# Second context attention: reciprocals in the step of their own scores, low parts of two weights in quarters; last feed-forward: the split of the experts' weights moved to ScalarE and VectorE

## The chip, the cores and the metric

One core of one Trainium2 chip. The metric is the device time of one execution in microseconds (us), the median of several. The engines named below are TensorE (PE; its weight loads are listed as PEld), VectorE (DVE), ScalarE (ACT), GpSimd (POOL) and SyncE (SP), which issues the DMAs.

## The reference, cut to what matters

Six blocks follow one another on `x` of 8 batches x 64 rows x 256 features. The two that the change touches are the fourth and the sixth.

```
# fourth block, L1_xattn: 64 queries against 256 context rows, 16 heads of 16 features
q = einsum('bsd,hdk->bhsk', layernorm(x), Wq) + bq;  k, v likewise from ctx_1024
scores = where(mask == 0, -1e9, q k^T / sqrt(16))
x = x + (softmax(scores) v) @ Wo + bo

# sixth block, L1_ffn: 8 experts of 512 hidden features and 4 that pass the input on, best 2 of 12
logits = einsum('btd,ed->bte', z, gate_w) + expert_bias        # z = layernorm(x)
w = softmax over the best two, 0 elsewhere
h = silu(einsum('btd,efd->btef', z, w1));  y = einsum('btef,edf->bted', h, w2)
x = x + einsum('bte,bted->btd', w[..., :8], y) + sum(w[..., 8:]) * z
```

The fifth block (`L1_attn`, causal self-attention with 16 heads) stands between the two.

## The kernel before, in words

Each engine runs a list of instructions written out by hand; semaphores tie them together. `job_order()` lists the jobs that write PSUM in TensorE's order. Job number n uses bank n modulo 8: `claim` waits until the bank is free, `finished` until a job is written, `written` until its result was taken out.

*Second context attention* (names with `d`). The outer loop runs over step i, the batch; within it s = 0 to 3 is a group of four of the 16 heads, in two halves of 256 columns. TensorE (`second_attention`, L681 on) in step i: for the pair s = 0, 1 it transposes the probabilities of batch i-1 (`turned_pair`, matmuls on L623), scores batch i (`scores_pair`, L697), then computes the keys of batch i+1 (L542) and the outputs of batch i-2 (`pv`, L711); for the pair s = 2, 3 it transposes, scores, and computes the values (L589). VectorE in step i, for each s: `masked` adds the mask, takes the maximum (L1677) and negates it (L1682, tile `nmx`); `invert` takes the reciprocal of the sums (L1690, tile `rinv`) of the group *before*; `transposed` copies the transposed probabilities out of PSUM (L1697); after s = 1, `attended` (L1617, L1620) picks the diagonal blocks of the outputs. ScalarE computes the exponentials (L1124) with their sums, scales the second half of the even groups (`scale_last`, L1156) and evicts keys and values. POOL scales the other six halves of a batch (`scale`, L2138), builds the block diagonal of later queries (`pair_diagonal`, L2129), and after batches 2 and 4 computes the low part of one weight matrix of the next block (`low_part`, L2154).

High and low parts: some matrices are held as the sum of two numbers of type fp32r, `high = round(raw)` and `low = raw - high`, and a product is three matmuls (`split_matmul`, L561). The high parts of the query and key weights of the fifth block are cast by VectorE at the ends of steps 1 and 2 (`high_part`, L1726).

*Last feed-forward* (names with `f`). For expert e TensorE computes four chunks of the first layer over all 512 rows (24 matmuls of 512 columns, operands in `f_w1`), then the second layer of expert e-1 (48 matmuls of 256 columns). ScalarE applies silu to each chunk (L1381) and rounds it (L1383); VectorE subtracts for the low part (`low_hidden`, L2037) and adds the weighted outputs to `X` (L2079). The weights of an expert, 128 x 2048 numbers, land in one of two tiles `f_raw` and are split into one of three pairs `f_split`, in the tiles KQV, CTX and RB: VectorE casts (`split_weights`, L1450, waiting for the DMA and for the second layer of expert e-3) and POOL subtracts (L2171, at the end of its program). The load of expert e waits for the low part of expert e-2. TensorE waits for the low part of expert e before its first layer. Expert 0's subtraction is VectorE's own (L2005). VectorE calls `split_weights` for expert 1 between the outputs of the fifth block, for expert 2 behind `low_hidden(0)`, and for expert e+2 behind the sums of expert e-1.

Of the kernel before, what the change touches and what calls it, by code (L numbers as in the profile page):

```python
# [47 lines left out]
ALU = mybir.AluOpType  # L48
# [10 lines left out]
NE = 8  # L59
# [208 lines left out]
def _build(nc, A, out, ctx):  # L268
# [252 lines left out]
    def _(pe):  # L521
# [157 lines left out]
        def second_attention():  # L679

            def turned_pair(b, s0):  # L681
                for s in (s0, s0 + 1):
                    pe.wait_ge(S("d_scaled"), 4 * b + s + 1)
                    if s == s0:
                        pe.wait_ge(S("d_scaled_act"), 2 * b + s // 2 + 1)
                    turned_probs(("dPT", b, s), PR[:, s, :])
# [224 lines left out]
        def project(n, h, chunks):  # L911
            w, i = (e_wq, 0) if n == "eq" else (e_wk, 1)
            written(pe, ("eT", h))
            pe.wait_ge(S("e_w_low"), i + 1)
            for f in chunks:
                ps = claim(pe, (n, h, f)).rearrange("p (c n) -> p c n", c=2)
                for c in range(2):
                    out_at = slice((2 * f + c) * P, (2 * f + c + 1) * P)
                    for k in range(2):
                        ins = split_matmul(ps[:, c, :], lambda a: w[a][:, k, out_at],  # L920
                                           lambda b: x_split[b][:, k, half[h]], k == 0, k == 1)
                ins.then_inc(filled((n, h, f)), 1)
# [147 lines left out]
    def _(act):  # L1070
# [88 lines left out]
        def second_attention():  # L1159
            for b in range(NB):  # L1160
                for s in range(4):
                    act.wait_ge(S("d_max"), 4 * b + s + 1)
                    if b >= 2:
                        act.wait_ge(S("d_rinv"), 4 * (b - 1))
                    exponentials(b, 4, s, PR[:, s, :], s).then_inc(S("d_p"), 1)
                    if s == 1:
                        scale_last(b, 0)
                        if b + 1 < NB:
                            keys("d", "xk_b", b + 1)
                    if s == 3:  # L1170
                        scale_last(b, 2)
                        values_of("d", b)

        TABLE = "natural_log_exp_and_others"
# [195 lines left out]
        gate_input(1)  # L1370
        act.preload_act_table_set("silu_and_others")
        for e in range(NE):
            if e == 1:
                act.wait_ge(S("f_gap"), 1)
                act.activation(sm[:, 0:4], sm[:, 0:4], ACT.Exp).then_inc(S("f_exp"), 1)
            for f in range(4):
                ps = finished(act, ("f1", e, f))
                if e >= 2:
# [4 lines left out]
                act.activation(f_hid[e % 2][0][:, f, :], f_act[e % 2][:, f, :], ACT.Copy)\  # L1383
                   .then_inc(S("f_high"), 1)


    @block.vector
    def _(dve):
# [55 lines left out]

        def split_weights(e):

            dve.wait_ge(S(f"ld_f{e % 2}"), 16 * (e // 2 + 1))
            if e >= 3:
                finished(dve, ("f2", e - 3, 1))
            dve.tensor_copy(f_split[e % 3][0], f_raw[e % 2]).then_inc(S("f_w_high"), 1)  # L1450


# [216 lines left out]
        def second_attention():  # L1669
# [29 lines left out]
            for i in range(NB + 2):  # L1699
                for s in range(4):  # L1700
                    if i < NB:
                        masked(i, s)
                    if i < NB and s > 0:
                        invert(i, s - 1)
                    if s == 0 and 0 < i <= NB:
                        invert(i - 1, 3)
                    if 0 < i <= NB:
                        transposed(i - 1, s)
                    if s == 1 and i > 1:
                        attended("d", i - 2, 14, "xv_b")  # L1710
# [291 lines left out]
        low_stream(1)  # L2002
        split_weights(0)
        dve.wait_ge(S("f_w_high"), 1)
        dve.tensor_tensor(f_split[0][1], f_raw[0], f_split[0][0], ALU.subtract).then_inc(S("f_w_low"), 1)  # L2005
        biased(0)
# [34 lines left out]
        norm_half(0, "f_z")  # L2041
        split_weights(1)
        low_outputs(3)
# [9 lines left out]
        low_hidden(0)  # L2053
        split_weights(2)
        dve.wait_ge(S("ld_iota12"), 16)
# [14 lines left out]
        for e in range(1, NE + 1):  # L2070
            if e < NE:
                if e >= 2:
                    finished(dve, ("f2", e - 2, 1))
                low_hidden(e)
            for h in range(NH):
                name = ("f2", e - 1, h)
# [6 lines left out]
                written(dve, name)  # L2083
            if e + 2 < NE:
                split_weights(e + 2)


    @block.gpsimd
    def _(pool):
# [29 lines left out]
        def second_attention():  # L2119
# [13 lines left out]
            def scale(b, s):  # L2133

                pool.wait_ge(S("d_rinv"), 4 * b + s + 1)
                for pr in range(1 + s % 2):
                    at = PR[:, s, pr * 256:(pr + 1) * 256]
# [5 lines left out]
            for b in range(NB):  # L2143
                for s in range(4):
                    scale(b, s)
                    if s == 2 and b + 2 < NB:
                        pair_diagonal(b + 2)
                if b in (2, 4):
                    low_part((b - 2) // 2)

        def low_part(i):

            pool.wait_ge(S("e_w_high"), i + 1)
            pool.tensor_tensor(e_low[i], e_raw[i], e_high[i], ALU.subtract).then_inc(S("e_w_low"), 1)  # L2154

# [12 lines left out]
        second_attention()  # L2168
        for e in range(1, NE):
            pool.wait_ge(S("f_w_high"), e + 1)  # L2170
            pool.tensor_tensor(f_split[e % 3][1], f_raw[e % 2], f_split[e % 3][0], ALU.subtract)\  # L2171
                .then_inc(S("f_w_low"), 1)

# [97 lines left out]
```

## Time and profile before

| | value |
|---|---|
| median of 3 runs | 607.93 us (607.91 to 609.98) |
| the profiled execution's own time | 604.65 us |
| its span | 602.5 us |
| busy PE / DVE / ACT / POOL | 532.8 (88%) / 442.8 (73%) / 278.7 (46%) / 146.5 (24%) |
| chain that ended last, by engine | PE 62%, DVE 20%, POOL 6%, ACT 6%, issue 3%, DMA 2% |
| mean granted TensorE clock | 0.936 |

The span runs from the first to the last instruction of the profiled execution; its own time is 2.15 us more. A row of a timeline gives the start in us, the duration, the engine, the line of the kernel, the operation with its output and input tiles, and in brackets how long the engine had been idle before it and which instruction ended that. A row with x8 joins eight instructions in a row. The chain of waits is followed back from the last instruction to whatever released each step.

### The profile page before, as it was taken

How to read it: one execution, taken by the hardware profiler on the slowest of the kernel's cores; microseconds unless marked ns; L12 is line 12 of the kernel's file. 1: busy time of each engine (PE TensorE's matmuls, PEld its weight loads, DVE VectorE, ACT ScalarE, POOL GpSimd, SP SyncE). 2: the span in 40 equal slices, each digit the busy share in tenths (PEclk: the TensorE clock that was granted, in tenths of full speed). 3: DMA queues.
4: the chain of work that ended last, by engine and by line, in shares of the span. 5: the costliest groups of instructions: out<-in, count | busy, mean ns of one | idle time of the engine just before them, and what ended most of it. 6: DMA issues, size and time to landing. Idle time of an engine off the chain costs nothing.

```text
span 602.5 us, 12473 instructions
## 1 busy us (share of the span) xinstructions
PE 532.8 (88%) x4922; PEld 449.7 (75%) x4922; DVE 442.8 (73%) x1183; ACT 278.7 (46%) x581; POOL 146.5 (24%) x131
## 2 busy tenths in 40 slices
PE   5699999899898968998997898798899968989997
PEld 4578888688675757887786575566789869879987
DVE  3888788879774875566975786767886965998763
ACT  3346665442255774663313664643335214824350
POOL 0235544310010100000001785944000020344330
PEclk9969999699799997889999997988899979989999
DMA  8940000000020003000009000000020001122101
GB/s 280 415 174 2 2 2 2 3 1 0 2 71 1 2 2 89 2 1 2 2 1 407 12 1 2 0 1 2 2 72 1 3 1 71 71 71 86 54 1 36
DMA packets 8393, 29.34 MB, mean 49 GB/s; under 512 B 1808, under 2 KB 3472, under 8 KB 6032
## 3 DMA queue, kind: packets, MB, share of 16 engines
q1 hardware_dynamic: 8336, 28.55, 13.0%
q8 instruction: 40, 0.66, 0.4%
q14 instruction: 17, 0.14, 0.1%
HBM read 28.02 MB, written 0.52 MB: 47 GB/s over the span
## 4 chain that ended last, share of the span: by engine, by line
PE 62%; DVE 20%; POOL 6%; ACT 6%; issue 3%; DMA 2%; SPq 1%; DVEq 0%; ACTq 0%
PE psum L561 18%; PE psum L542 13%; PE psum L603 7%; DVE RC L1549 4%; PE psum L573 4%; POOL PR L2138 4%; PE psum L623 3%; PE psum L589 3%; PE psum L697 2%; PE psum L552 2%; PE psum L650 2%; DMA RA<-in_q_w 2%; ACT RC L1104 2%; PE psum L636 2%; POOL RC_r L2154 1%
## 5 line engine op out<-in xcount | busy, mean ns | idle before, releaser
L1104 ACT ACTIVATE RC<-BIG,nbias 128x2048 bf16<-128x2048 uint16 x31 | 62.0, 2000 | 29.4 <-DVE nbias L1497 25.8
L1549 DVE TENSOR_SCALAR RC<-BIG,cand 128x2048 bf16<-128x2048 uint16 x93 | 67.0, 776 | 0.0
L573 PEld LDWEIGHTS psum<-onesb,RC 128*128 128x128 bf16 x1488 | 43.4, 97 | 17.5 <-issue 9.7
L2138 POOL TENSOR_SCALAR PR<-PR,rinv 128x256 f32<-128x256 f32 x48 | 45.5, 962 | 34.2 <-DVE rinv L1690 34.1
L573 PE MATMUL psum<-onesb,RC 128*128 128x1 bf16 x1488 | 45.6, 164 | 8.9 <-DVE RC L1549 7.0
L1124 ACT ACTIVATE PR<-PR,nmx 128x256 f32<-128x256 f32 x64 | 32.0, 501 | 41.1 <-DVE nmx L1682 41.1
L2037 DVE TENSOR_TENSOR BIG_r<-RC,BIG_r 128x512 fp32r<-128x512 f32 x32 | 40.6, 1311 | 8.2 <-ACT BIG_r L1383 8.1
L2110 POOL TENSOR_SCALAR PR<-PR,rinv 128x256 f32<-128x256 f32 x32 | 33.1, 1047 | 49.2 <-DVE rinv L1639 49.2
L623 PE MATMUL psum<-ident,PR 128*128 128x128 f32 x192 | 30.8, 292 | 12.7 <-POOL PR L2138 12.7
L1677 DVE CUSTOM_DVE_ANT_0 PR<-psum,RB,rany 128x256 f32<-128x256 f32 x64 | 28.2, 478 | 17.5 <-PE psum L697 17.5
L623 PEld LDWEIGHTS psum<-ident,PR 128*128 128x128 f32 x192 | 23.7, 149 | 19.9 <-POOL PR L2138 16.3
L1381 ACT ACTIVATE RC<-psum 128x512 f32<-128x512 f32 x32 | 19.1, 596 | 37.8 <-PE psum L561 36.1
L542 PE MATMUL psum<-CTX,RA 128*128 128x256 f32 x128 | 35.9, 430 | 0.0
L2171 POOL TENSOR_TENSOR CTX_r<-RA,CTX_r 128x2048 fp32r<-128x2048 f32 x3 | 14.2, 4721 | 88.6 <-DVE CTX_r L1450 88.6
L542 PE MATMUL psum<-FT,RC 128*128 128x256 f32 x128 | 31.6, 401 | 3.6 <-DVE RC L1590 2.2
L542 PE MATMUL psum<-FT,RA 128*128 128x256 f32 x112 | 28.5, 409 | 5.7 <-ACT FT L1093 5.7
L2129 POOL TENSOR_TENSOR KQV<-FV,hmask 128x128 f32<-128x128 f32 x16 | 6.0, 399 | 112.4 <-DVE FV L1752 112.4
L589 PE MATMUL psum<-RA,CTX 128*128 128x256 f32 x128 | 32.7, 401 | 0.0
L603 PE MATMUL psum<-RC,BIG 128*128 128x256 f32 x128 | 31.2, 398 | 0.0
L542 PEld LDWEIGHTS psum<-CTX,RA 128*128 128x128 f32 x128 | 26.2, 214 | 6.6 <-issue 3.0
L542 PEld LDWEIGHTS psum<-FT,RC 128*128 128x128 f32 x128 | 24.5, 197 | 8.8 <-DVE RC L1590 3.6
L1086 ACT ACTIVATE lnv<-mv,eps 128x2 f32<-128x2 f32 x20 | 5.9, 293 | 54.1 <-DVE mv L1406 51.0
(275 smaller groups left out, 1344.5 us busy)
## 6 DMA issues: line engine op xcount, KB each, us to landing
RA<-in_fw SPq DMA_DIRECT2D x8, 1024.0 KB, 4.8
RC<-in_ffn_w SPq DMA_DIRECT2D x2, 1024.0 KB, 11.5
RA<-in_lin_w SPq DMA_DIRECT2D x2, 1024.0 KB, 18.3
CTX<-in_ctx SPq DMA_DIRECT2D x1, 1792.0 KB, 16.1
rows<-in_rows SPq DMA_DIRECT2D x1, 1674.0 KB, 6.9
RB<-in_mask SPq DMA_DIRECT2D x2, 512.0 KB, 6.0
RC<-in_eq_w SPq DMA_DIRECT2D x1, 1024.0 KB, 4.8
RC<-in_ek_w SPq DMA_DIRECT2D x1, 1024.0 KB, 6.9
```

Of the source, the lines that this page charges most:

```text
L542: ins = pe.matmul(ps[:, c, :], w[:, k, (c0 + c) * P:(c0 + c + 1) * P], src[:, k, tok], start=(k == 0), stop=(k == 1))
L561: ins = pe.matmul(dst, lhs(a), rhs(b), start=(first and n == 0), stop=(last and n == 2))
L573: ins = pe.matmul(ps[:, q:q + 1], smask[:, q, i * P:(i + 1) * P], onesb[:], start=(i == 0), stop=(i == 15))
L589: ins = pe.matmul(ps[:, kt, :], CTX[:, k, at:at + P], wv[:, k, :], start=(k == 0), stop=(k == 1))
L603: ins = pe.matmul(ps[:, j, :], hid[:, k, at:at + P], w2[:, k, :], start=(k == 0), stop=(k == 2 * n_f - 1))
L623: ins = pe.transpose(ps[:, i * P:(i + 1) * P], src[:, i * P:(i + 1) * P], ident[:])
L1104: act.activation(smask[:, 0, :], KEY[:, 0, :], ACT.Sign, bias=nbias[:], accum_out=signs[:])\
L1124: ins = act.activation(PR[:, r, pr * 256:(pr + 1) * 256], src[:, pr * 256:(pr + 1) * 256], ACT.Exp, bias=nmx[:, b % 2, j:j + 1], accum_out ...
L1549: dve.tensor_scalar(smask[:, q, :], key(q, phase), cand[:, q:q + 1], None, ALU.is_lt)\
L2037: dve.tensor_tensor(f_hid[e % 2][1][:, f, :], f_act[e % 2][:, f, :], f_hid[e % 2][0][:, f, :], ALU.subtract).then_inc(S("f_low"), 1)
L2110: ins = pool.tensor_scalar(at, at, rinv[:, b % 2, 2 * s + pr:2 * s + pr + 1], None, ALU.mult)
L2138: ins = pool.tensor_scalar(at, at, rinv[:, b % 2, 2 * s + pr:2 * s + pr + 1], None, ALU.mult)
```

## The change

In the second context attention TensorE's wait for ScalarE's scaled half moves from the first to the second group of a pair. ScalarE scales the second half of the odd groups, behind the keys and behind the values, and POOL both halves of the even groups and the first half of the odd ones. VectorE takes both reciprocals of a pair inside the pair: `invert(i, s-1)` and `invert(i, s)` at odd s. POOL's two subtractions of 2048 columns become eight of 512: those of the query weights behind group 1 of batches 2 to 5, those of the key weights behind group 3 of batches 4 to 7; TensorE waits for 4 and 8 signals instead of 1 and 2.

In the last feed-forward ScalarE rounds the weights of expert e+2 behind its chunks of expert e (VectorE still rounds experts 0 and 1), and VectorE subtracts for the low part, behind `low_hidden(e)`; POOL's loop is gone.

```diff
 turned_pair (TensorE)
-                    if s == s0:
+                    if s > s0:
                         pe.wait_ge(S("d_scaled_act"), 2 * b + s // 2 + 1)
 project (TensorE)
-            pe.wait_ge(S("e_w_low"), i + 1)
+            pe.wait_ge(S("e_w_low"), 4 * (i + 1))
 second_attention (ScalarE)
                     if s == 1:
-                        scale_last(b, 0)
                         if b + 1 < NB:
                             keys("d", "xk_b", b + 1)
+                        scale_last(b, 1)
                     if s == 3:
-                        scale_last(b, 2)
                         values_of("d", b)
+                        scale_last(b, 3)
 last feed-forward (ScalarE)
+        def round_weights(e):
+            act.wait_ge(S(f"ld_f{e % 2}"), 16 * (e // 2 + 1))
+            if e >= 3:
+                finished(act, ("f2", e - 3, 1))
+            act.activation(f_split[e % 3][0], f_raw[e % 2], ACT.Copy).then_inc(S("f_w_high"), 1)
...
+            if e + 2 < NE:
+                round_weights(e + 2)
 last feed-forward (VectorE)
-        def split_weights(e):
+        def round_weights(e):
             dve.wait_ge(S(f"ld_f{e % 2}"), 16 * (e // 2 + 1))
-            if e >= 3:
-                finished(dve, ("f2", e - 3, 1))
             dve.tensor_copy(f_split[e % 3][0], f_raw[e % 2]).then_inc(S("f_w_high"), 1)
+        def low_weights(e):
+            dve.wait_ge(S("f_w_high"), e + 1)
+            dve.tensor_tensor(f_split[e % 3][1], f_raw[e % 2], f_split[e % 3][0], ALU.subtract)\
+               .then_inc(S("f_w_low"), 1)
 second_attention (VectorE)
                     if i < NB:
                         masked(i, s)
-                    if i < NB and s > 0:
-                        invert(i, s - 1)
-                    if s == 0 and 0 < i <= NB:
-                        invert(i - 1, 3)
+                        if s % 2:
+                            invert(i, s - 1)
                     if 0 < i <= NB:
                         transposed(i - 1, s)
+                    if i < NB and s % 2:
+                        invert(i, s)
 program of VectorE
-        split_weights(1)
+        round_weights(1)
+        low_weights(1)
...
         low_hidden(0)
-        split_weights(2)
+        low_weights(2)
...
                 low_hidden(e)
+                if e + 2 < NE:
+                    low_weights(e + 2)
...
-            if e + 2 < NE:
-                split_weights(e + 2)
 second_attention (POOL)
-                for pr in range(1 + s % 2):
+                for pr in range(2 - s % 2):
...
-                if b in (2, 4):
-                    low_part((b - 2) // 2)
+                    if s == 1 and 2 <= b < 6:
+                        low_part(0, b - 2)
+                    if s == 3 and 4 <= b:
+                        low_part(1, b - 4)
...
-        def low_part(i):
+        def low_part(i, q):
             pool.wait_ge(S("e_w_high"), i + 1)
-            pool.tensor_tensor(e_low[i], e_raw[i], e_high[i], ALU.subtract).then_inc(S("e_w_low"), 1)
+            at = slice(512 * q, 512 * q + 512)
+            pool.tensor_tensor(e_low[i][:, at], e_raw[i][:, at], e_high[i][:, at], ALU.subtract)\
+                .then_inc(S("e_w_low"), 1)
 program of POOL
-        for e in range(1, NE):
-            pool.wait_ge(S("f_w_high"), e + 1)
-            pool.tensor_tensor(f_split[e % 3][1], f_raw[e % 2], f_split[e % 3][0], ALU.subtract)\
-                .then_inc(S("f_w_low"), 1)
```

## Rows read from the trace of the kernel before

**Rows 1.** Page, part 2: granted TensorE clock in 40 slices, tenths of full speed.
```profile
PEclk9969999699799997889999997988899979989999
```

**Rows 2.** Chain of waits, last feed-forward: start us, us, engine, tile, line.
```profile
513.10 0.64 ACT BIG_r L1383
...
530.15 4.95 POOL KQV_r L2171
```

**Rows 3.** Timeline, TensorE, second attention: start, us, instruction, [idle before <-releaser].
```profile
333.78 1.13 PE L697 MATMUL psum<-KQV 32*128 32x256 f32 x8
...
343.57 1.13 PE L697 MATMUL psum<-KQV 32*128 32x256 f32 x8
...
346.56 1.08 PE L711 MATMUL psum<-PT,KQV 128*32 128x128 f32 x32
347.57 1.09 PE L623 MATMUL psum<-ident,PR 128*128 128x128 f32 x8
...
353.53 1.13 PE L697 MATMUL psum<-KQV 32*128 32x256 f32 x8
...
403.70 1.13 PE L697 MATMUL psum<-KQV 32*128 32x256 f32 x8
...
418.87 3.72 PE L552 MATMUL psum<-RA,FT 128*128 128x256 f32 x16
```

**Rows 4.** Timelines of VectorE, ScalarE and POOL in one step of it.
```profile
348.11 0.59 DVE L1617 TENSOR_SCALAR FT<-psum,hmask,cols 128x64 f32<-128x64 f32 x2
...
349.76 0.48 DVE L1677 CUSTOM_DVE_ANT_0 PR<-psum,RB,rany 128x256 f32<-128x256 f32 x1 [0.68 <-PE psum L697]
...
350.80 0.17 DVE L1690 RECIPROCAL rinv<-sums 128x2 f32<-128x2 f32 x1
...
351.47 0.47 DVE L1677 CUSTOM_DVE_ANT_0 PR<-psum,RB,rany 128x256 f32<-128x256 f32 x1
...
352.39 0.17 DVE L1682 TENSOR_SCALAR nmx<-rmx 128x2 f32<-128x2 f32 x1
...
351.80 0.18 ACT L1124 ACTIVATION_READ_ACCUMULATOR PR<-PR,nmx 128x1 f32 x1
...
351.06 1.83 POOL L2138 TENSOR_SCALAR PR<-PR,rinv 128x256 f32<-128x256 f32 x2 [2.33 <-DVE rinv L1690]
```

**Rows 5.** Windows: busy us per engine (instructions), granted clock, DMA.
```profile
366.00:372.00 6.00, 6.00 (x28) 3.96 (x32) 3.50 (x14) 2.51 (x10) 3.38 (x5) 0.50 0.00 1
```

**Rows 6.** Timelines of POOL and VectorE around the first POOL subtraction.
```profile
354.63 0.76 POOL L2129 TENSOR_TENSOR KQV<-FV,hmask 128x128 f32<-128x128 f32 x2
...
357.79 4.53 POOL L2154 TENSOR_TENSOR RC_r<-RC,BIG_r 128x2048 fp32r<-128x2048 f32 x1
...
353.17 1.25 DVE L1726 CAST RB_r<-RC 128x2048 fp32r<-128x2048 f32 x1
...
360.65 1.70 DVE L1682 TENSOR_SCALAR nmx<-rmx 128x2 f32<-128x2 f32 x1
```

**Rows 7.** Timelines of TensorE and VectorE, last feed-forward.
```profile
527.16 6.02 PE L561 MATMUL psum<-CTX_r,BIG_r 128*128 128x256 f32 x48 [0.61 <-DVE BIG_r L2037]
535.14 0.50 PE L561 MATMUL psum<-FV_r,KQV_r 128*128 128x512 f32 x1 [1.96 <-POOL KQV_r L2171]
...
542.37 5.92 PE L561 MATMUL psum<-RB_r,BIG_r 128*128 128x256 f32 x48
...
553.59 5.92 PE L561 MATMUL psum<-KQV_r,BIG_r 128*128 128x256 f32 x48
...
515.92 4.40 DVE L2059 TENSOR_TENSOR sm<-sm 128x4 f32<-128x4 f32 x1
...
524.61 2.50 DVE L2037 TENSOR_TENSOR BIG_r<-RC,BIG_r 128x512 fp32r<-128x512 f32 x4
```

**Rows 8.** Groups by line: busy us, mean ns of one.
```profile
L2001 DVE TENSOR_TENSOR RC_r<-RC,CTX_r 128x2048 fp32r<-128x2048 f32 x1 | 2.3, 2293 | 0.0
...
L1256 ACT ACTIVATE PT<-RC 128x2048 f32<-128x2048 f32 x1 | 1.9, 1904 | 0.0
```

More of the change, by code:

```diff
@@ L2002, in _ @@
         low_stream(1)
-        split_weights(0)
-        dve.wait_ge(S("f_w_high"), 1)
-        dve.tensor_tensor(f_split[0][1], f_raw[0], f_split[0][0], ALU.subtract).then_inc(S("f_w_low"), 1)
+        round_weights(0)
+        low_weights(0)
         biased(0)
```

## The prediction

> **What bounds the kernel now.** The page comes first, and on it the line of TensorE's clock: six slices of the second half stand below 9, so the clock falls for short stretches and the rest runs at or near the full 2.4 GHz [rows 1]. Next is the chain of waits in order of time. In the last feed-forward it holds one POOL instruction of 4.95 us, the low parts of expert 3's weights, which TensorE waited for [rows 2]. The timelines by engine then show two places.
>
> *Second context attention.* The reader should see TensorE's order: scores of a pair of groups, keys, outputs, turned probabilities, scores of the second pair, values. I call the start of the scores of batch 1's first pair S(1); it is at 333.78 us, S(2) at 343.57, S(3) at 353.53, S(7) at 403.70, and the output projection that ends the stage at 418.87 [rows 3]. A batch costs TensorE, from the distances between these starts, 2.99 (scores and keys, 343.57 to 346.56) + 1.01 (outputs) + 1.0 (turning a pair; its row says 1.09 with the drain) = 5.0 us, and a second half of scores and values (as many matmuls of the same kinds, 2.99) and turning 1.0 = 4.0 us: 9.0 us in all. The steps take 9.8 to 10.0 us at first, and 50.2 us for the four from S(3) to S(7), 12.5 each. So TensorE is waiting, and in places its clock is at half as well: the granted clock from 366 to 372 is 0.50, the 1.2 GHz level [rows 5].
>
> What it waits for is a loop. A group is scored, masked by VectorE (first masking 1.16 us after the scores' start), then VectorE takes the reciprocals of the *previous* group, POOL scales two halves (1.83 us), TensorE turns them and only then computes the next scores. From [rows 4]: 1.16 + 1.04 (mask and negated maximum, 349.76 to 350.80) + 0.26 (reciprocal to POOL) + 1.83 + about 0.6 (turning one group) = 4.9 us for half a batch, which is the 9.8 seen. Twice a POOL subtraction of 4.53 us stands in this loop as well [rows 6].
>
> *Last feed-forward.* A full expert costs 11.22 us (542.37 to 553.59). From the second layer of expert 1 (527.16) to that of expert 2 (542.37) it is 15.21 us, and 0.61 us of waiting stand in front. TensorE waits 1.96 us at 535.14 for POOL's low parts and then runs below the full clock for a while [rows 7].
>
> **The change part by part.**
>
> *Reciprocals in their own step.* Group s+1's reciprocal no longer stands behind the masking of the next pair, so the loop of 4.9 us is cut. The new loop runs over a whole batch. Take the start of a pair's first masking as 0 on VectorE. Maximum at 0.92, copy of turned probabilities from about 1.1, second masking at 1.71 less the reciprocal that moves away (0.08 apart from its neighbours), so 1.63; its end and the first reciprocal at 2.7; the copy to 3.4; the second reciprocal waits for ScalarE's two exponentials, which end 2.22 us after the start of a masking (349.76 to 351.98), so 3.9. A pair takes VectorE 4.0 us; the attended columns (348.11 and the op behind it) add 1.0 once a batch [rows 4]. So VectorE needs 4.0 + 1.0 + 4.0 = 9.0 us a batch, against TensorE's 9.0. The wait that goes on TensorE is replaced by a near tie of two engines.
>
> Is the latency covered? POOL scales the first group's two halves from 2.95 to 4.8 and one half of the second to 5.7 (in the second pair 6.5, with the 0.76 us of building the next queries' diagonal between [rows 6]). TensorE gets to that pair's turning about 7 us after it finished its scores, 5.9 us after VectorE's 0; with a lag of VectorE under about 1 us nothing waits. ScalarE's half of the second group comes behind the eviction of the keys, which starts at 3.9; even with 1 us for each of the two it is done by 5.9, when TensorE asks: hidden.
>
> *Which half is scaled where.* POOL's six halves a batch stay six, and ScalarE's two stay two: 0. Its cover is the 5.5 + 0.8 us of POOL in 9.0.
>
> *High parts* (VectorE cast, 1.25 us, at the ends of steps 1 and 2) are not moved, but VectorE has no spare time for them now: 2 x 1.25 = 2.5 us on the path instead of 0 to 2.5. I take 2.5.
>
> *Low parts in quarters.* 4.53 us become 4 x 1.13, twice. POOL has room for 2.3 us in a batch of 9.0 (6.3 + 2.3 = 8.6), so its own delay goes. The price is on VectorE. While POOL ran the long subtraction from 357.79 to 362.32, VectorE's negated maximum, normally 0.17 us (352.39), took 1.70 from 360.65 and ended at 362.35, with POOL; the maskings and copies around it kept their length [rows 4, 6]. In the new order POOL's quarter begins at 5.7 of the first pair and ends at 6.8, and the next pair's maximum comes at 5.0 + 0.92 = 5.9: it meets the quarter and waits 0.9. The quarter behind the second pair (6.5 to 7.6, that is 2.5 to 3.6 of the next pair) meets a maximum at 2.55 to 2.8: 0.8. The two products of the diagonal, 0.38 us each, meet a maximum once a batch, about 0.25; no row shows that pair together, so its bounds are 0 and 0.7. Bounds for a quarter are 0 (it falls between two maxima, which are 1.7 to 3.3 us apart) and its full 1.13. I take the values from the positions, 0.9, 0.8 and 0.25.
>
> The Trainium skill, "SBUF — State Buffer", section "Who interferes with whom", says that the port pair shared by VectorE and GpSimd goes to one instruction until it ends. The 1.70 us row agrees. The same section names every GpSimd instruction for a VectorE tensor_scalar in a two-port mode; the maximum at 352.39, inside POOL's scaling of 351.06 to 352.89, took 0.17 us and was not held. By the rule each maximum that meets a scaling would lose up to 0.9 us; by the row, nothing. I go by the row.
>
> Sum for the stage, on VectorE from the masking behind S(1) at 334.9 to the one behind S(7): 6 x 9.0 = 54.0, high parts 2.5, quarters of the first matrix in batches 2 to 5 4 x 0.9 = 3.6, quarters of the second met by then 2 x 0.8 = 1.6, diagonals 6 x 0.25 = 1.5: 63.2 us, so 398.1. From there 0.8 for one more quarter, 5.0 + 2.7 + 0.3 to the last pair's scaling, 2.75 of POOL, 0.9 turning, 0.8 copy, 1.1 outputs = 14.3: the projection starts at 412.4 instead of 418.87. **Gain 6.5 us**, with bounds: no held maximum gives 5.2 + 1.5 + 0.8 more, 14.0; every quarter and diagonal at its full price (8 x 1.13 + 6 x 0.7 for 7.5) leaves about 1.
>
> *Feed-forward: rounding on ScalarE, low parts on VectorE.* Removed: POOL's 4.95 us per expert, VectorE's cast of 1.2, and the time for which POOL holds VectorE (a 128x4 product took 4.40 us at 515.92). Added: ScalarE 1.90 per expert (nearest row: absolute values, 128x2048), VectorE 2.29 (the same subtraction in the attention before) [rows 7, 8]. Bounds for ScalarE's are 1.2 (VectorE's cast) and 2.3.
>
> Expert 2: ScalarE rounds when its copies of expert 0 end, 513.74 to 515.6 [rows 2], VectorE subtracts to 518.0, needed at 520.9. The chain of small ops that ended at 524.61 then ends about 522.9, and VectorE's low parts of expert 1 (2.5 us) at 525.4, before TensorE wants them at about 526.5: the 0.61 goes. ScalarE starts expert 1 1.9 us later, and its last piece is out at 523.1. Expert 3: rounding to 525.0, subtraction to 527.7; needed at 532.2, cover 4.5 us. The roundings after that start when the second layer of three experts back has been read, which is when TensorE begins a first layer, and end 1.9 us into it. VectorE waits there with its sums queued behind, and subtracts to 4.2 us; TensorE asks for these weights 11.2 us after that start, 7 us later. Of 11.22 us VectorE then needs 2.5 for its low parts of the hidden layer, 2.3 here and its four sums, with POOL's blocking gone. The DMA of the next raw weights goes out at VectorE's signal, earlier than at POOL's. So 15.21 becomes 11.22, and the 0.61 goes: **gain 4.6 us**, bounds 1.96 (only the wait named in the row) and 4.6. Expert 1's subtraction, 2.29 behind its cast near 492, lies in VectorE's idle time before the third tile's outputs: 0.
>
> Total 6.5 + 4.6 = 11.1 us. The profiled execution took 604.65 us (span 602.5 and 2.15 around it), so it would take 593.5; the median of the three runs stands 3.3 above it, at 607.93, so **596.8** there.
>
> **The rivals.**
>
> *Quarters fall between maxima* (0.20). For: two maxima are up to 3.3 us apart and a shift of 1 us frees them; against: POOL's start hangs on VectorE's own reciprocal, so the distance repeats. Gain 14.0 + 4.6: 589.3.
>
> *The wait changes hands* (0.22): VectorE now waits for exponentials of its own step, 0.5 us in each pair, and every small wait adds to an engine without slack; the attention gains 0 to 3 and only the experts gain. For: 9.0 against 9.0 us. Against: even at full prices about 1 us is left. 607.9 - 4.6 - 1 = 602.3, 600 to 603.5.
>
> *Half clock* (0.08), on the other side. A stretch like 366 to 372 runs 6 us at 1.2 GHz and loses 3.0 [rows 5]; what stood before it was the 4.53 us subtraction and the waits on both sides of it [rows 6]. If each of six batches, whose idle time I put at 1 to 2 us, brought one on, 6 x 3.0 = 18 us come on top of my sum: 614.8. It decides from four stretches on (11.1 / 3.0). Against: the steps from S(1) to S(3) idle 0.8 and 1.0 us (9.8 and 10.0 against 9.0), and their slices, the 23rd and 24th, keep a 9 in the clock's line [rows 1].
>
> *Not what it says.* That the experts' new chain makes TensorE wait as long as POOL did needs 4.5 us of cover used up; I count it in the second rival.
>
> **How the numbers follow.** Forecast 0.50 at 596.8, own range 593 to 600. The range of 8 in 10 takes most of the first two rivals and leaves the half clock out: 587 to 604. This kernel can tell about 0.5% (3 us) from no change. Faster by more: all but the last rival and a corner of the second, 0.90; within 0.04; slower 0.06.
>
> **What would show it.** Starts of the scores about 10 us apart, 9.0 if quarters are free; no 4.5 us POOL instruction from 350 to 420; maxima of 1 us beside POOL's quarters; POOL silent in the experts, each expert 11.2 us from the first on, and no clock below 1.00 there. I am wrong if VectorE idles in the attention while steps are over 10 us, if new stretches at half clock appear, or if TensorE waits for the low weights of experts 2 to 7.

## The result and the profile after

Four timed executions of the changed kernel took 601.79 us in the median (598.48 to 602.25), four of the kernel before 607.92 (602.7 to 609.98): ratio 0.9898, 95% interval 0.9855 to 0.9941, or 6.1 us less. Timed a second time on another occasion, the same two kernels gave 596.49 and 608.22 us, ratio 0.980 (0.971 to 0.989), 11.7 us less. The forecast was 596.8 us. Both intervals lie under 1; why two measurements of one kernel differ by 5 us is explained below only in part. One of the changed kernel's four executions on the second occasion (602.28 us), like four of ten of "attention alone" and two of four of "quarters that wait" in the table below, counts as slow, over 1.5% above the fastest of its kernel: the ratios leave such executions out, the medians do not.

The profile page of the changed kernel: span, busy shares, engines on the chain of waits.

```profile
span 600.1 us, 12479 instructions
...
PE 533.2 (89%) x4922; PEld 452.6 (75%) x4922; DVE 429.9 (72%) x1184; ACT 288.3 (48%) x587; POOL 113.8 (19%) x130
...
PE 63%; DVE 24%; ACT 7%; issue 5%; POOL 0%; DMA 0%; SPq 0%; DVEq 0%; ACTq 0%
```

POOL, which was on 6% of the chain, is on none of it. The span is only 2.4 us shorter. To see why, I cut both executions at TensorE instructions that both have: S(1), the start of the scores of batch 1 in the second context attention, the output projection that ends that stage, and the second layers of experts 0 and 7.

| stretch | before | after | difference |
|---|---|---|---|
| start to S(1), code unchanged | 333.78 | 342.97 | +9.19 |
| S(1) to the projection | 85.09 | 77.17 | -7.92 |
| projection to second layer of expert 0, code nearly unchanged | 96.30 | 97.33 | +1.03 |
| second layer of expert 0 to that of expert 7 | 77.83 | 73.07 | -4.76 |

TensorE's timeline of the second attention after the change; line L697 is the scores, L711 the outputs of a batch, L552 the projection; what ended an engine's idle time stands in brackets (answering [rows 3]).

```profile
342.97 1.13 PE L697 MATMUL psum<-KQV 32*128 32x256 f32 x8
...
361.30 1.13 PE L697 MATMUL psum<-KQV 32*128 32x256 f32 x8 [0.16 <-DVE BIG L1710]
...
368.31 1.13 PE L697 MATMUL psum<-KQV 32*128 32x256 f32 x8 [0.90 <-DVE PT L1710]
...
374.00 1.99 PE L542 MATMUL psum<-CTX,RA 128*128 128x256 f32 x8 [0.51 <-DVE PT L1710]
...
389.09 1.13 PE L697 MATMUL psum<-KQV 32*128 32x256 f32 x8 [0.91 <-DVE PT L1710]
...
403.62 1.13 PE L697 MATMUL psum<-KQV 32*128 32x256 f32 x8
...
414.19 1.08 PE L711 MATMUL psum<-PT,KQV 128*32 128x128 f32 x32 [2.52 <-DVE PT L1710]
...
420.14 4.79 PE L552 MATMUL psum<-RA,FT 128*128 128x256 f32 x16
```

The starts of the first pairs of scores are at 342.97, 350.88, 361.30, 372.35, 382.51, 393.18 and 403.62: steps of 7.9, 10.4, 11.1, 10.2, 10.7 and 10.4 us, where before they grew from 9.8 to 13.1. From batch 2 on TensorE waited for VectorE's copy on L1710, which frees a PSUM bank: 0.90 and 0.91 us ahead of the second pair's scores (368.31, 389.09), 0.51 ahead of the keys (374.00), 0.9 to 1.6 us in a batch. The last two rows are the end of the stage: 2.52 us of idle time before the outputs of batch 6, and a projection that takes 4.79 us instead of 3.72.

VectorE's negated maximum (L1695, L1682 before) and what POOL did at that moment (answering [rows 6]): three maxima that were held, one that was not, and the POOL instructions that held them.

```profile
356.20 0.17 DVE L1695 TENSOR_SCALAR nmx<-rmx 128x2 f32<-128x2 f32 x1
...
359.51 1.05 DVE L1695 TENSOR_SCALAR nmx<-rmx 128x2 f32<-128x2 f32 x1
...
375.54 0.45 DVE L1695 TENSOR_SCALAR nmx<-rmx 128x2 f32<-128x2 f32 x1
...
387.58 0.72 DVE L1695 TENSOR_SCALAR nmx<-rmx 128x2 f32<-128x2 f32 x1
...
359.26 1.27 POOL L2170 TENSOR_TENSOR RC_r<-RC,BIG_r 128x512 fp32r<-128x512 f32 x1
...
375.20 0.76 POOL L2142 TENSOR_TENSOR KQV<-FV,hmask 128x128 f32<-128x128 f32 x2
...
386.99 1.28 POOL L2170 TENSOR_TENSOR RC_r<-RC,RB_r 128x512 fp32r<-128x512 f32 x1
```

The maximum normally takes 0.17 us. It took 1.05 us beside a quarter from 359.26 to 360.53, 0.45 beside the two products for the queries' diagonal, and 0.72 beside a quarter of the second matrix that had started earlier. What the maxima up to S(7) took beyond 0.17 us each adds up to 5.7 us; VectorE waits behind each of them.

The experts, TensorE, VectorE and ScalarE (answering [rows 7, 8]):

```profile
517.47 5.92 PE L561 MATMUL psum<-KQV_r,BIG_r 128*128 128x256 f32 x48
...
528.69 5.92 PE L561 MATMUL psum<-CTX_r,BIG_r 128*128 128x256 f32 x48
...
590.54 5.92 PE L561 MATMUL psum<-CTX_r,BIG_r 128*128 128x256 f32 x48
...
517.87 2.29 DVE L1462 TENSOR_TENSOR RB_r<-RA,RB_r 128x2048 fp32r<-128x2048 f32 x1 [1.11 <-ACT RB_r L1377]
...
520.49 0.16 DVE L2072 TENSOR_TENSOR sm<-sm 128x4 f32<-128x4 f32 x1
...
524.94 2.50 DVE L2049 TENSOR_TENSOR BIG_r<-RC,BIG_r 128x512 fp32r<-128x512 f32 x4
527.35 2.28 DVE L1462 TENSOR_TENSOR KQV_r<-RA,KQV_r 128x2048 fp32r<-128x2048 f32 x1
...
515.94 1.90 ACT L1377 ACTIVATE RB_r<-RA 128x2048 fp32r<-128x2048 f32 x1
```

From the second layer of expert 0 on no row of TensorE has a bracket, and each expert takes 11.22 us. ScalarE's rounding takes 1.90 us, VectorE's subtraction 2.29, and the 128x4 product that POOL had held for 4.40 us takes 0.16 (520.49).

What is left is the stretch ahead of S(1). The windows up to S(1), the kernel before first, then the changed one with a window at the end of its attention; the granted clock is the number after POOL's count, the third from the end.

```profile
0.00:333.78 333.78, 293.67 (x2790) 242.47 (x2791) 241.48 (x761) 163.40 (x315) 57.91 (x66) 0.93 0.18 66
```

```profile
0.00:342.97 342.97, 301.59 (x2790) 248.66 (x2790) 241.70 (x761) 163.05 (x314) 56.94 (x66) 0.91 0.18 65
...
410.00:420.00 10.00, 6.38 (x84) 4.79 (x82) 7.25 (x23) 3.10 (x11) 4.92 (x6) 0.78 0.01 2
```

The mean granted clock up to the same instruction was 0.93 before and 0.91 after. As an estimate from these rows, 7% of 333.78 us and 9% of 342.97 us are 23 and 31 us of full speed that were not granted, a difference of 8 us, so most of the 9.2. At the end of the attention the clock was 0.78: part of that window was at the 1.2 GHz level, and so the projection ran its 16 matmuls slower (+1.0 us).

### The profile page after: what moved, and what is told of

It reads as the page before. It is cut to its first block, busy times and chain, and to the rows that moved or that the text cites. A ratio compares the mean times of both kernels' runs of the same rounds, so it can differ in the third digit from the quotient of the medians.

```text
span 600.1 us, 12479 instructions
## 1 busy us (share of the span) xinstructions
PE 533.2 (89%) x4922; PEld 452.6 (75%) x4922; DVE 429.9 (72%) x1184; ACT 288.3 (48%) x587; POOL 113.8 (19%) x130
## 3 DMA queue, kind: packets, MB, share of 16 engines
q1 hardware_dynamic: 8336, 28.55, 13.1%
## 4 chain that ended last, share of the span: by engine, by line
PE 63%; DVE 24%; ACT 7%; issue 5%; POOL 0%; DMA 0%; SPq 0%; DVEq 0%; ACTq 0%
PE psum L561 22%; PE psum L542 13%; PE psum L603 7%; DVE PR L1690 4%; DVE RC L1562 4%; PE psum L573 4%; PE psum L552 3%; PE psum L589 2%; PE psum L650 2%; ACT PR L1124 2%; PE psum L636 2%; PE psum L772 1%; ACT RC L1104 1%; DVE FT L1630 1%; PE psum L533 1%
## 5 line engine op out<-in xcount | busy, mean ns | idle before, releaser
L542 PE MATMUL psum<-FT,RA 128*128 128x256 f32 x112 | 32.2, 447 | 5.7 <-ACT FT L1093 5.7
L542 PE MATMUL psum<-CTX,RA 128*128 128x256 f32 x128 | 33.8, 410 | 2.0 <-DVE PT L1710 1.0
L542 PEld LDWEIGHTS psum<-FT,RA 128*128 128x128 f32 x112 | 24.3, 225 | 11.0 <-ACT FT L1093 7.2
L589 PE MATMUL psum<-RA,CTX 128*128 128x256 f32 x128 | 31.3, 387 | 0.2 <-DVE PT L1710 0.2
L542 PEld LDWEIGHTS psum<-CTX,RA 128*128 128x128 f32 x128 | 24.8, 203 | 7.8 <-DVE PT L1710 2.2
L623 PE MATMUL psum<-ident,PR 128*128 128x128 f32 x192 | 29.3, 287 | 1.4 <-POOL PR L2151 1.4
L561 PE MATMUL psum<-RB_r,BIG_r 128*128 128x256 f32 x160 | 26.4, 298 | 3.9 <-DVE BIG_r L1998 3.9
L589 PEld LDWEIGHTS psum<-RA,CTX 128*128 128x128 f32 x128 | 24.0, 192 | 6.0 <-issue 2.0
```

Source lines behind the costliest of these rows:

```text
L542: ins = pe.matmul(ps[:, c, :], w[:, k, (c0 + c) * P:(c0 + c + 1) * P], src[:, k, tok], start=(k == 0), stop=(k == 1))
L561: ins = pe.matmul(dst, lhs(a), rhs(b), start=(first and n == 0), stop=(last and n == 2))
L589: ins = pe.matmul(ps[:, kt, :], CTX[:, k, at:at + P], wv[:, k, :], start=(k == 0), stop=(k == 1))
L623: ins = pe.transpose(ps[:, i * P:(i + 1) * P], src[:, i * P:(i + 1) * P], ident[:])
```

## The experiments

Twelve runs followed: the two kernels again and ten edits of them, each profiled and timed. This table has the stretches of each profile, cut at the same instructions, and the median with the ratio to the kernel before (runs of the same occasion, 95% interval where there is one).

| kernel | S(1) at | steps from S(1) to S(7) | attention | experts | median | ratio |
|---|---|---|---|---|---|---|
| before, again | 338.4 | 9.8 9.9 12.1 13.2 12.6 12.3 | 85.1 | 77.8 | 608.9 | 1.000 (0.996 to 1.005) |
| after, again | 343.3 | 7.9 10.4 11.1 10.2 10.7 10.4 | 77.2 | 73.1 | 596.5 | 0.980 (0.971 to 0.989) |
| attention alone | 337.4 | 7.9 10.4 11.1 10.1 10.7 10.4 | 77.1 | 77.8 | 602.2 | 0.987 (0.982 to 0.992) |
| experts alone | 333.5 | 9.8 10.0 12.2 13.1 12.6 12.3 | 85.1 | 73.1 | 602.8 | 0.993 (0.989 to 0.997) |
| maximum by tensor_reduce | 343.2 | 7.9 9.9 10.2 9.0 9.0 9.0 | 71.4 | 73.1 | 592.3 | 0.974 (0.968 to 0.981) |
| quarters that wait | 338.3 | 7.9 10.2 10.2 9.3 9.3 9.3 | 71.7 | 73.1 | 592.7 | none |
| whole subtractions | 335.2 | 7.9 10.2 17.2 8.9 15.7 8.9 | 85.3 | 73.1 | 601.2 | 0.991 (0.987 to 0.994) |
| tensor_reduce, early high parts | 337.7 | 7.9 8.9 8.9 8.9 9.0 9.0 | 68.7 | 73.1 | 587.3 | 0.969 (0.962 to 0.977) |
| the same, pairs masked together | 340.4 | 8.6 9.4 9.5 9.5 9.5 9.5 | 70.5 | 73.1 | 589.7 | 0.971 (0.968 to 0.974) |
| old order, with quarters | 334.7 | 9.8 9.9 10.6 9.9 9.9 9.9 | 75.5 | 73.1 | 592.0 | 0.975 (0.971 to 0.978) |
| whole, tensor_reduce | 339.9 | 7.9 9.9 12.6 8.9 11.5 8.9 | 74.8 | 73.1 | 596.7 | 0.981 (0.977 to 0.986) |
| old order, tensor_reduce, early high parts | 338.0 | 9.8 9.9 10.0 9.9 9.9 9.9 | 74.7 | 73.1 | 593.2 | 0.976 (0.970 to 0.982) |

**Where did the unchanged part lose 9 us?** The two kernels once more, without an edit.

> The kernel before, once more. Theory 1 (the part ahead of the second context attention, whose code is the same, takes different times from one execution to the next, by where TensorE's half-clock stretches fall): the start of the scores of batch 1, 333.8 us in the first profile, falls anywhere from 333 to 344 us; attention from there to the output projection 85 us, time 602 to 610. Theory 2 (the change itself slows the part ahead by about 9 us, by the place of its code or by the start): it stands at 334 us within 1.5 us again.

> The changed kernel, once more. Theory 1: the start of the scores of batch 1, 343.0 us in the first profile, falls anywhere from 333 to 344; from it to the output projection 77 us, and 73.1 us from the second layer of expert 0 to that of expert 7, both within 1.5 us. Theory 2: it stands at 343 us within 1.5 us, as in every kernel that has the change.

The kernel before reached S(1) at 338.4 us this time, 4.6 later than in its first profile; the changed one at 343.3, as late as at first. In eleven of the fourteen profiles the code ahead of S(1) is the same but for VectorE's order in the attention's first steps (the three with early high parts move two casts there). The four of these with the old order stand at 333.5 to 338.4 us, the seven with the new order at 335.2 to 343.3. So Theory 2, a fixed 9 us for the change, falls: the kernel before varies by 4.6 us by itself, and a kernel with the new order came in at 335.2. The stretches that follow repeat to 0.1 us. That the change leaves the stretch alone is not shown, though. The two groups average 335.1 and 340.0 us, and the changed kernel's eight timed executions average 598.9 us, 8.8 less than the 607.7 of twenty-nine of the kernel before, where the later stretches give 11.7. A later start goes with a lower mean clock up to S(1) in the profiles of the two kernels: 0.93 at 333.8 us, 0.92 at 338.4 (the kernel before, again), 0.91 at 343.0. What sets the half clock off, and whether the change has a part in it, stays open.

**Each part alone.** The attention part with the old split of the experts' weights:

```diff
@@ VectorE, last feed-forward: as before
-                if e + 2 < NE:
-                    low_weights(e + 2)
+            if e + 2 < NE:
+                round_weights(e + 2)      # with its wait for ("f2", e - 3, 1)
@@ POOL: its loop over the experts is back; ScalarE rounds nothing
```

> The changed attention with the old split of the experts' weights. Theory 1: attention 77 us from the scores of batch 1 to the projection, experts 77.8 us, 7 us faster than before on the median. Rival (the attention's gain is an accident of the clock): attention 80 to 85 us, time within 3 us of before.

Attention 77.1, experts 77.8 us. TensorE among the experts, with the two waits of the kernel before:

```profile
523.88 6.01 PE L561 MATMUL psum<-CTX_r,BIG_r 128*128 128x256 f32 x48 [0.62 <-DVE BIG_r L2043]
531.86 0.50 PE L561 MATMUL psum<-FV_r,KQV_r 128*128 128x512 f32 x1 [1.97 <-POOL KQV_r L2181]
...
539.03 5.92 PE L561 MATMUL psum<-RB_r,BIG_r 128*128 128x256 f32 x48
```

The 0.62 us for VectorE and 1.97 us for POOL are back, and from 531.86 the first layer of expert 3 takes 7.17 us. The median is 6.1 us under that of the kernel before, 7.9 by the stretch.

The experts' part with the old attention:

```diff
@@ the attention: order of the reciprocals, choice of the halves and both POOL subtractions as before
```

> The old attention with the new split of the experts' weights. Theory 1: attention 85 us, experts 73.1 us, 4.7 us faster than before. Rival (what TensorE saves among the experts is given back as half clock or at the end): under 2 us faster.

Attention 85.1, experts 73.1 us: 4.8 us less there, 5.5 in the median. The rival (given back, under 2 us faster) falls by the stretch and the median, though the interval of the ratio reaches to 0.997, 1.8 us.

**Is the held maximum the price?** The negation can be taken by an instruction of another kind.

```diff
-                dve.tensor_scalar(nmx[...], rmx[...], -1.0, None, ALU.mult).then_inc(S("d_max"), 1)
+                dve.tensor_reduce(nmx[...], rmx[...].unsqueeze(2), AX.X, ALU.max, negate=True)\
+                   .then_inc(S("d_max"), 1)
```

> The changed kernel with the negated maximum taken by a tensor_reduce over one element in place of the tensor_scalar. Theory 1 (the tensor_scalar is held by POOL's two-input instructions: 1.05, 0.45 and 0.72 us instead of 0.17): it takes under 0.3 us everywhere, steps with quarters fall from 10.2 to 11.1 us to 9.3 to 9.8, the attention from 77.2 to about 72.5 us. Rival A (any VectorE instruction is held by POOL's subtraction): the long ones stay, 77 us. Rival B (VectorE's own time sets the pace and the holding is hidden): they go, but the attention stays within 1 us of 77.

Line L1695 of this kernel (min/median/max in ns), and one maximum with the copy behind it, at the place where the changed kernel had 1.05 us:

```profile
L1695 DVE TENSOR_REDUCE nmx<-rmx x32: 154/155/156, 338.3 to 407.3; 128x2 f32<-128x2 f32 x32
...
359.43 0.15 DVE L1695 TENSOR_REDUCE nmx<-rmx 128x2 f32<-128x2 f32 x1
359.50 0.68 DVE L1710 COPY BIG<-psum 128x512 f32<-128x512 f32 x1
```

All 32 took 154 to 156 ns, the steps of batches 4 to 6 fell to 9.0 us and the attention from 77.2 to 71.4. So the holding was on the path at about its full sum (5.7 us of holding, 5.8 us gained), and VectorE in the attention wasn't hiding it. Both rivals fall.

The other way round, POOL waits until the maximum is out:

```diff
-                    if s == 1 and 2 <= b < 6:
-                        low_part(0, b - 2)
-                    if s == 3 and 4 <= b:
-                        low_part(1, b - 4)
+                    if s == 1 and b >= 2:
+                        pool.wait_ge(S("d_max"), 4 * b + 3)
+                        low_part((b - 2) // 4, (b - 2) % 4)
+            for q in (2, 3):
+                low_part(1, q)
```

> The changed kernel with POOL's quarters made to wait until the third group's negated maximum is out: one in each of batches 2 to 7, two behind the last batch. Theory 1: no maximum meets a quarter, the 1.05 and 0.72 us are gone, the 0.45 beside the queries' diagonal stays, the attention takes about 73.5 us. Rival B: within 1 us of 77.

Line L1695 again, and one of POOL's quarters with its wait:

```profile
L1695 DVE TENSOR_SCALAR nmx<-rmx x32: 169/170/448, 333.3 to 403.7; 128x2 f32<-128x2 f32 x32
...
365.30 1.28 POOL L2171 TENSOR_TENSOR RC_r<-RC,BIG_r 128x512 fp32r<-128x512 f32 x1 [0.47 <-DVE nmx L1695]
```

The longest maximum is 0.45 us, beside the diagonal; 71.7 us of attention, 1.8 less than expected. POOL idled 0.47 us before the quarter and nobody waited for it.

**What do the quarters do?** The new order with whole subtractions:

```diff
-                    if s == 1 and 2 <= b < 6:
-                        low_part(0, b - 2)
-                    if s == 3 and 4 <= b:
-                        low_part(1, b - 4)
+                if b in (2, 4):
+                    low_part((b - 2) // 2)       # 2048 columns
```

> The changed kernel with POOL's two subtractions whole, 4.5 us behind batches 2 and 4, as before. Theory 1: VectorE's maximum is held up to 4 us once for each, and POOL's scaling comes 3 us late, so the steps of batches 3 and 5 take 13 to 14 us, the others 9.3 to 9.6; attention 77 to 80 us, within 3 us of the quarters. Rival (the quarters are what makes the attention faster): 83 us or more.

This missed my expectation, and the rival (83 us or more, the quarters are what makes the attention faster) came: 85.3 us, as much as the kernel before. TensorE around the first subtraction, then VectorE's maximum and POOL's instruction:

```profile
363.29 1.83 PE L697 MATMUL psum<-KQV 32*128 32x256 f32 x8 [4.58 <-DVE PT L1710]
365.05 3.78 PE L589 MATMUL psum<-RA,CTX 128*128 128x256 f32 x8
...
370.47 1.13 PE L697 MATMUL psum<-KQV 32*128 32x256 f32 x8
...
358.57 3.92 DVE L1695 TENSOR_SCALAR nmx<-rmx 128x2 f32<-128x2 f32 x1
...
357.96 4.50 POOL L2167 TENSOR_TENSOR RC_r<-RC,BIG_r 128x2048 fp32r<-128x2048 f32 x1
```

The maximum was held 3.92 us, as I had expected, but the exponentials, the copy and the bank behind it stood still too: TensorE idled 4.58 us, and what followed ran at the 1.2 GHz level (values 3.78 us instead of 1.99). The step takes 17.2 us. With the tensor_reduce in addition:

```diff
+ both edits: whole subtractions, maximum by tensor_reduce
```

> The changed kernel with POOL's subtractions whole and the negated maximum by a tensor_reduce. Theory 1 (what the whole subtraction costs is VectorE's maximum held for 3.9 us, TensorE's 4.6 us of waiting behind it and the half clock after that): steps 3 and 5 fall from 17.2 and 15.7 to 12 us at most, attention from 85.3 to 74 to 77 us. Rival (POOL's own delay of 4.5 us is enough): they stay over 14 us, attention over 80.

```profile
363.98 1.13 PE L697 MATMUL psum<-KQV 32*128 32x256 f32 x8 [0.91 <-DVE PT L1710]
...
368.72 0.65 PE L623 MATMUL psum<-ident,PR 128*128 128x128 f32 x4 [1.68 <-POOL PR L2151]
```

74.8 us: the 10.5 us that go all hang on one kind of VectorE instruction being held. What stays is POOL's own delay, 1.68 us of waiting for the scaling, without half clock behind it. The steps were 12.6 and 11.5, one a little over the 12 that I expected as the most.

And the old order with the quarters:

```diff
@@ VectorE
+                    if i < NB and s > 0:
+                        invert(i, s - 1)
+                    if s == 0 and 0 < i <= NB:
+                        invert(i - 1, 3)
@@ POOL, ScalarE: scaled halves as before (one of an even group, two of an odd one)
```

> The changed kernel with the old order of the reciprocals and the old choice of the scaled halves: quarters and the experts' part alone. Theory 1 (in the old order TensorE waits for a loop of 4.9 us per pair, VectorE has time to spare, so a quarter costs its length in POOL's part of the loop and its holding is partly hidden): steps 9.8 to 11.5 us, no half clock, attention 74 to 78 us. Rival (the new order is what the gain comes from): 82 us or more.

TensorE's waits and one of POOL's quarters:

```profile
353.88 0.66 PE L623 MATMUL psum<-ident,PR 128*128 128x128 f32 x4 [0.84 <-POOL PR L2151]
...
364.44 0.66 PE L623 MATMUL psum<-ident,PR 128*128 128x128 f32 x4 [0.85 <-POOL PR L2151]
...
374.39 0.66 PE L623 MATMUL psum<-ident,PR 128*128 128x128 f32 x4 [0.84 <-POOL PR L2151]
...
353.79 1.27 POOL L2170 TENSOR_TENSOR RC_r<-RC,BIG_r 128x512 fp32r<-128x512 f32 x1
```

75.5 us, **1.7 us less than with the new order**. In the old order a quarter falls at another moment: the longest maximum on L1695 is 0.34 us, and TensorE waits for the scaling of the loop as before, 0.84 or 0.85 us once in most batches. So with this placing of POOL's work the new order (of the reciprocals and of the scaled halves) makes the attention slower, and the gain of the change there is the quarters'.

**Is VectorE's time what is left?** The casts for the high parts move to where VectorE waits for TensorE anyway:

```diff
-        for h in range(NH):
-            queries("dq", h, "xq_b", 0.25)
+        queries("dq", 0, "xq_b", 0.25)
+        high_part(0)
+        high_part(1)
+        queries("dq", 1, "xq_b", 0.25)
@@ second_attention
-                if i in (1, 2):
-                    high_part(i - 1)
```

> As the kernel with the tensor_reduce, and the two casts for the high parts are moved ahead of the attention, between the two halves of the queries, where VectorE waits 4.7 us for TensorE. Theory 1 (VectorE has no spare time in the attention, TensorE's work of 9.0 us a batch is next): steps 1 and 2 lose the 1.25 us each, attention about 70 us, every step 9.0 to 9.4. Rival B: within 1 us of the kernel with the tensor_reduce.

Window from S(1) to S(7), and line L1695:

```profile
337.70:390.00 52.30, 52.20 (x448) 40.40 (x448) 44.62 (x179) 37.75 (x126) 44.45 (x54) 1.00 0.01 2
...
L1695 DVE TENSOR_REDUCE nmx<-rmx x32: 154/155/157, 332.7 to 399.4; 128x2 f32<-128x2 f32 x32
```

TensorE is busy 52.20 of 52.30 us at a clock of 1.00: it is the bound, at 8.9 to 9.0 us a batch. The attention takes 68.7 us, 2.7 less than with the tensor_reduce alone, for two casts of 1.25 us, and the kernel 587.3 us, the fastest of all: 0.969 of the kernel before (0.962 to 0.977) and, across occasions, 14.5 us under the changed one's first median, 9.2 under its second.

Would the old order do as well once nothing holds VectorE?

```diff
+ tensor_reduce and early high parts, with the order and the halves of the kernel before
```

> The kernel with the tensor_reduce and the early high parts, but the old order of the reciprocals and the old choice of the scaled halves; quarters stay. Theory 1 (the old order is bound by its loop of 4.9 us a pair, the new one by engines, so the new order pays only where VectorE is neither held nor loaded): steps 9.8 to 9.9 us, attention 74.5 to 75.5 us, 6 to 7 us slower there than with the new order (68.7). Rival (the order makes no difference, the holding and the high parts do): attention under 71 us.

```profile
367.07 0.66 PE L623 MATMUL psum<-ident,PR 128*128 128x128 f32 x4 [0.85 <-POOL PR L2151]
```

No: 74.7 us. The steps stay at 9.9 us, and the wait of 0.85 us for POOL's scaling stays in each. Here the new order is worth 6.0 us.

The last idle time of VectorE's list, its wait for the exponentials, can be filled by masking both groups first:

```diff
-                for s in range(4): masked(i, s); (odd s) invert(i, s - 1); transposed(i - 1, s); (odd s) invert(i, s)
+                for s in (0, 2):
+                    masked(i, s); masked(i, s + 1); invert(i, s)
+                    transposed(i - 1, s); transposed(i - 1, s + 1); invert(i, s + 1)
```

> As the kernel with the tensor_reduce and the high parts ahead of the attention; VectorE masks both groups of a pair first and copies the two turned groups after the first reciprocal. Theory 1 (VectorE's wait for the exponentials of its own step, 0.5 us in each pair, is gone, but TensorE's own 9.0 us a batch already sets the pace): steps stay at 8.9 to 9.0 us, attention 68 to 69 us, within 1 us of the kernel without it. Rival (VectorE still sets it): steps 8.5 us, attention 65 to 66 us.

Neither of the two: it is slower, 9.5 us a step and 70.5 us. TensorE's scores, once in each batch:

```profile
377.33 1.13 PE L697 MATMUL psum<-KQV 32*128 32x256 f32 x8 [0.52 <-DVE BIG L1710]
...
396.26 1.13 PE L697 MATMUL psum<-KQV 32*128 32x256 f32 x8 [0.51 <-DVE BIG L1710]
```

They wait 0.52 us for the copy on L1710. The turned groups leave their PSUM banks one masking later, and the bank is what the next scores need. VectorE's order is also the order in which banks come free.

## Why the prediction was right, and where it was not

*The whole.* 596.8 us were forecast, in a range of 587 to 604; the two medians are 601.8 and 596.5. By stretches 11.1 us were forecast (6.5 in the attention, 4.6 among the experts) and 7.9 + 4.8 - 1.0 = 11.7 came; by the medians 6.1 and 11.7 came, so that the second is close to the forecast time is in part luck. What the forecast had no term for is the stretch ahead: I took the profile of before as standing 3.3 us under its median, which the repetitions bear out (S(1) at 333.8, the second lowest of fourteen), but gave no width to the code that didn't change. It lay between 333.5 and 343.3 us in the profiles, a spread of 9.8 us, more than either gain.

*VectorE's sum in the attention* came out nearly term by term. From the masking behind S(1) to that behind S(7): 63.2 forecast, 61.1 measured (344.14 to 405.28). High parts 2.5: 2.7, from the run that moves them. Quarters of the first matrix 0.9 each: 1.05 less 0.17 measured. Diagonals 0.25 in each of six batches: 0.28 in four of them. Quarters of the second matrix 0.8: 0.55, mis-sized, since the pair behind a held maximum starts later than I had set it. The quarter itself took 1.27 us, not the 1.13 of a fourth of 4.53. The first step was 7.9 us instead of 10.3 between scores, because TensorE had not yet to wait for VectorE's lag. The end was forecast at 14.3 and took 14.9.

*The experts* came out as worked: 0.61 and the 15.21 us are gone, low parts of expert 2 ready at 520.2, the chain of small instructions ending at 524.9, and TensorE without a wait.

*The step that failed is what the gain was put down to.* I wrote that the loop of 4.9 us a pair is cut and that the price of the quarters comes on top. I never worked out what the old order would do with quarters. It makes 75.5 us, the new one 77.2; with whole subtractions they make 85.1 and 85.3. So of the four combinations the order alone gives nothing (+0.2 us), with quarters it costs 1.7, and the quarters give 9.6 and 8.1. What they take away stands in the kernel before: the four steps from S(3) to S(7) took 50.2 us, where its own loop asks for 4 x 9.9 = 39.6. The other 10.6 us I named (the subtraction in the loop, the half clock) but gave no term of their own. TensorE behind the first whole subtraction, then the attention's window, S(1) to the projection:

```profile
363.28 0.66 PE L623 MATMUL psum<-ident,PR 128*128 128x128 f32 x4 [1.67 <-POOL PR L2138]
365.08 0.73 PE L623 MATMUL psum<-ident,PR 128*128 128x128 f32 x4 [1.15 <-POOL PR L2138]
...
333.78:418.87 85.09, 72.29 (x593) 52.77 (x592) 62.60 (x224) 45.01 (x149) 55.57 (x59) 0.90 0.01 1
```

The same window of the changed kernel, of the old order with quarters, and of the new order with whole subtractions:

```profile
342.97:420.14 77.17, 65.92 (x593) 49.91 (x592) 65.08 (x224) 45.51 (x151) 56.86 (x65) 0.97 0.01 1
```

```profile
334.74:410.19 75.45, 66.03 (x593) 49.09 (x592) 60.23 (x224) 45.23 (x149) 56.53 (x65) 0.98 0.01 2
```

```profile
335.16:420.48 85.32, 71.76 (x594) 54.16 (x593) 68.06 (x224) 45.69 (x151) 55.81 (x59) 0.89 0.01 1
```

The granted clock is 0.90 and 0.89 with whole subtractions, 0.97 and 0.98 with quarters. As an estimate, 0.10 x 85.09 = 8.5 us of full speed were missing in the kernel before and 0.02 x 75.45 = 1.5 with quarters in its order: up to 7 of the 9.6 us are half clock that no longer occurs, the rest waiting. The loop was cut, but what came in its place, VectorE with 9.0 us of its own and 0.9 us of holding per quarter, is longer than the 9.9 us loop. Only with the holding and the high parts off VectorE is the order worth its 6 us.

*The rival in which the wait changes hands* named this mechanism, but expected its price in the exponentials. The two rivals on the quarters and on the half clock: quarters do not fall between maxima in the new order (but do in the old one), and no half-clock stretch was left between S(1) and S(7); the one at the end cost 1.0 us. The Trainium skill, "SBUF — State Buffer", section "Who interferes with whom", says of tensor_reduce that it never contends on trn2; the 32 maxima at 154 to 156 ns agree. The rule of the same section that the prediction set beside the row, under which a tensor_scalar is held by any GpSimd instruction, is not borne out for POOL's scalings, which have one input: beside them alone the maxima took 0.17 to 0.31 us, most of them 0.17. Beside POOL's instructions with two inputs it is.

## What to carry to other kernels

Before crediting a reordering, work out the other combinations: of the two edits made together in the attention, one gave all of the gain and the other cost a little. Where GpSimd runs instructions with two inputs, look at each short VectorE tensor_scalar on a critical chain: another kind of instruction for the same result was worth 5.8 us here. Compare stretches between common instructions, not spans: the later stretches repeated to 0.1 us while the spans of one kernel moved by several.

## What was not expected of the hardware

A held instruction of 0.17 us can cost more than it is held: 3.92 us of holding led to 4.58 us of TensorE idling and then matmuls at the 1.2 GHz level, 10.5 us for two such events. It also goes the other way round: beside VectorE's cast of 1.25 us (353.17 in the kernel before) one of POOL's scalings took 1.80 us instead of 0.93. And the kernel before took 333.8 and 338.4 us to the same instruction, with nothing changed at all.
